# Splitting the dense layers' operands earlier and in smaller pieces in a CIN tower kernel

**Profiler page.** How to read it: one execution, slowest core, us unless ns; L and a number is a source line. 1 busy time by engine, 2 the same in 40 slices (tenths; PEclk the granted TensorE clock), 3 DMA queues, 4 the chain that set the end, 5 groups by cost and what they waited for, 6 DMA issues and landing times.

```text
span 1285.7 us, 20725 instructions
## 1 busy us (share of the span) xinstructions
PE 1253.3 (97%) x5482; PEld 935.4 (73%) x5482; DVE 1016.8 (79%) x2940; ACT 868.5 (68%) x2839; POOL 972.1 (76%) x843
## 2 busy tenths in 40 slices
PE   2999999999999999999999999999999999999999
PEld 1776777777787777777777777777778777777777
DVE  4888888888758888888856888888875888768983
ACT  3666777777647777777746777777754777657872
POOL 7778898888847888888856888888875888746640
PEclk9999999999999999999999999999999999999999
DMA  6423632223330233333212332222332122320200
GB/s 173 102 62 87 158 74 52 58 67 71 71 70 7 67 70 71 72 71 71 58 25 61 71 71 65 53 47 56 67 70 70 23 56 66 71 69 4 53 2 1
DMA packets 130302, 81.37 MB, mean 63 GB/s; under 512 B 91255, under 2 KB 98935, under 8 KB 130056
## 3 DMA queue, kind: packets, MB, share of 16 engines
q1 hardware_dynamic: 119794, 77.27, 25.1%
q0 software_dynamic: 10240, 2.64, 3.1%
q10 hardware_dynamic: 150, 0.12, 0.0%
HBM read 73.42 MB, written 3.94 MB: 60 GB/s over the span
## 4 chain that ended last, share of the span: by engine, by line
PE 89%; DVE 3%; POOL 2%; DMA 2%; ACT 2%; issue 1%; SPq 0%; ACTq 0%; DVEq 0%; POOLq 0%
PE x_ps L530 14%; PE y_dve L551 11%; PE y_dve L552 11%; PE y_act L551 10%; PE y_dve L553 10%; PE y_act L552 10%; PE y_act L553 10%; PE g_ps L582 5%; PE g_ps L568 3%; POOL e L450 2%; DVE partial L833 1%; ACT scaled L686 1%; DMA rotated<-e_rows 1%; POOL partial L490 1%; PE x_ps L568 1%
## 5 line engine op out<-in xcount | busy, mean ns | idle before, releaser
L686 ACT ACTIVATE scaled<-y_act,ec 128x128 f32<-128x128 f32 x2556 | 731.9, 372 | 368.3 <-PE y_act L553 367.3
L833 DVE SCALAR_TENSOR_TENSOR partial<-y_dve,ec,partial 128x128 f32<-128x128 f32 x2544 | 698.9, 340 | 220.6 <-PE y_dve L553 202.6
L490 POOL TENSOR_TENSOR partial<-partial,scaled 128x512 f32<-128x512 f32 x383 | 496.6, 1297 | 102.3 <-ACT scaled L686 76.3
L450 POOL DMA_INDIRECT e<-in_table,ids_all x320 | 306.2, 957 | 56.7 <-issue 23.6
L551 PE MATMUL y_dve<-k1h,x1h 128*128 128x512 f32 x641 | 324.8, 507 | 3.3 <-DVE partial L833 2.2
L551 PE MATMUL y_act<-k1h,x1h 128*128 128x512 f32 x639 | 282.6, 442 | 1.4 <-issue 1.2
L552 PE MATMUL y_dve<-k1l,x1h 128*128 128x512 f32 x641 | 251.4, 392 | 0.0
L553 PE MATMUL y_dve<-k1h,x1l 128*128 128x512 f32 x641 | 250.2, 390 | 0.0
L552 PE MATMUL y_act<-k1l,x1h 128*128 128x512 f32 x639 | 249.9, 391 | 0.0
L553 PE MATMUL y_act<-k1h,x1l 128*128 128x512 f32 x639 | 249.1, 390 | 0.0
L490 POOL TENSOR_TENSOR partial<-scaled 128x512 f32<-128x512 f32 x128 | 165.5, 1293 | 108.9 <-ACT scaled L686 102.5
(11 more groups left out here) (140 smaller groups left out, 629.5 us busy)
## 6 DMA issues: line engine op xcount, KB each, us to landing
rotated<-e_rows SPq DMA_DIRECT2D x93, 560.0 KB
rotated<-e_rows SPq DMA_DIRECT2D x93, 80.0 KB
e<-in_table,ids_all POOLq DMA_INDIRECT x320, 6.5
ebd<-ec SPq DMA_DIRECT2D x256, 10.0 KB
G<-in_k_t SPq DMA_DIRECT2D x5, 512.0 KB, 5.6
k<-in_k_t SPq DMA_DIRECT2D x1, 2560.0 KB, 16.2
e_rows<-e SPq DMA_DIRECT2D x31, 80.0 KB, 2.4
e_rows<-e SPq DMA_DIRECT2D x31, 40.0 KB, 2.8
```

What stands on the lines that cost most here:

```text
L450: pool.indirect_dma_start(e[n % 3][:, g * D:(g + 1) * D], None, table, bass.IndirectOffsetOnAxis(ap=ids_all[:, n, g:g + 1], axis=0))\
L490: nc.gpsimd.tensor_tensor(into, first, scaled[:, i % RING, :], ALU.add).then_inc(sum_step, 1)
L686: ins = nc.scalar.activation(scaled[:, i % RING, k * P:(k + 1) * P], y_act[i % YA][:, k * P:(k + 1) * P], ACT.Copy, scale=ec[n % 4][:, j, ...
L833: nc.vector.scalar_tensor_tensor(out=into, in0=y_dve[i % YD][:, k * P:(k + 1) * P], scalar=ec[n % 4][:, j, m:m + 1], in1=into if c else su ...
```

**Starting point.**

- time, median of 3 runs: 1286.56 us (1285.59 to 1286.76)
- time of the profiled execution: 1287.45 us
- its span: 1285.7 us
- PE busy: 1253.3 us, 97% of the span
- DVE busy: 1016.8 us, 79%
- ACT busy: 868.5 us, 68%
- POOL busy: 972.1 us, 76%
- PE share of the chain that ended last: 89%
- PE busy in 1170 to 1200 us: 30.00 of 30.00 us
- PE busy in 1200 to 1240 us: 37.59 of 40.00 us
- DVE busy in the same 40 us: 37.38 us
- DVE, low parts of z, third at 1204.19 us: 0.68, 0.69 (after 1.48 idle, released by ACT), 1.49 us
- DVE, low part of w1 (128x1536) at 1218.82 us: 1.76 us
- DVE, one chunk (4 operations): 1.12 us
- DVE, one merge (L845): 1.07 us

**Reference program.**

```python
e = stack([tbl_m[ids[:, m]] for m in range(40)], axis=1)      # 1024 samples x 40 fields x 16
x, sums = e, []
for k in (k0, k1, k2):                                        # (128,40,40), (128,128,40), (128,128,40)
    x = einsum('bhd,bmd,ohm->bod', x, e, k)
    sums.append(x.sum(-1))
z = concatenate(sums, axis=1)                                 # 1024 x 384
h = concatenate([z, dense_ctx], axis=1)                       # 1024 x 400
h = maximum(h @ W_top1 + b_top1, 0)                           # 400 x 512
h = maximum(h @ W_top2 + b_top2, 0)                           # 512 x 256
y = h @ W_top3                                                # 256 x 1
```

**Modification.** The six splits become eight for the first dense layer: the 128x1536 weight split is cut into three of 128x512. High parts (ScalarE) and low parts (VectorE) get slots of their own, the low part three or more chunks behind; they stand in blocks 108, 112, 116, 120, 122 and 123, none in the last quad (124 to 127). The low part of z is written over z itself and that of w1 over w1 itself; the high part of w1 takes the place that the low part of z had. SyncE starts the weights' loads before it waits to place quad 31's diagonal, w1 with a semaphore of its own, and GpSimd clears the context rows at block 120 instead of 122. The matmuls and the sizes of all else stay.

```diff
-        rotated_even = sb("rotated0", [P, GROUPS + 1, QC])
+        rotated_even, late_low = shared("rotated0", [P, GROUPS + 1, QC])
-        z = [sb(f"z{i}", [P, B]) for i in range(3)]
+        z, z_low = zip(*(shared(f"z{i}", [P, B]) for i in range(3)))
-        w1z_hi, w1z_lo = rows_late[:, 0:3 * H1], rows_late[:, 3 * H1:6 * H1]
+        w1z_hi, w1z_lo = pieces(G_half, 3, 3), pieces(late_low[:].rearrange("p g c -> p (g c)"), 0, 3)
-        z_lo = [pieces(G_half, 3, 3), [*pieces(k1h, 8, 2), *pieces(k1l, 0, 1)]]
+        z_lo = [[z_low[i][:, half * QC:(half + 1) * QC] for i in range(3)] for half in range(2)]
...
+                if n == QUADS - 2:
+                    sp.wait_ge(l1_step, GROUPS * (len(UNITS) - 1))
+                    sp.dma_start(w1z, w1[0:3 * P, :].rearrange("(k p) n -> p k n", p=P)).then_inc(w1_in, 16)
+                    sp.dma_start(w2s, w2.rearrange("(k p) n -> p k n", p=P)).then_inc(late_in, 16)
+                    sp.wait_ge(context_cleared, 1)
+                    for rows in CONTEXT_ROWS:
+                        sp.dma_start(w1d[rows, :], w1[3 * P:3 * P + DC, :]).then_inc(late_in, 16)
+                        sp.dma_start(dense[rows, :], dense_t).then_inc(late_in, 16)
                 if n + 1 < QUADS:
                     place_diagonal(n + 1)
...
-            sp.wait_ge(l1_step, GROUPS * (len(UNITS) - 1))
-            sp.dma_start(w1z, w1[0:3 * P, :].rearrange("(k p) n -> p k n", p=P)).then_inc(late_in, 16)
...
...
-        SPLITS = [*((z[i][:, 0:QC], z_hi[0][i], z_lo[0][i]) for i in range(3)), (w1z_flat, w1z_hi, w1z_lo),
+        SPLITS = [*((z[i][:, 0:QC], z_hi[0][i], z_lo[0][i]) for i in range(3)),
+                  *((w1z[:, i, :], w1z_hi[i], w1z_lo[i]) for i in range(3)),
                   (w1d, w1d_split, None), (dense, dense_split, None), (w2_flat, w2_hi, w2_lo), (w3s[:], w3_hi, w3_lo),
...
-        SPLITS_AT = {(BLOCKS - 7, 4): 0, (BLOCKS - 7, 7): 1, (BLOCKS - 6, 4): 2, (BLOCKS - 4, 4): 3, (BLOCKS - 4, 8): 4,
-                     (BLOCKS - 3, 4): 5}
+        HIGHS_AT = {(BLOCKS - 20, 2): 0, (BLOCKS - 16, 2): 1, (BLOCKS - 12, 2): 2, (BLOCKS - 8, 2): 3, (BLOCKS - 8, 6): 4,
+                    (BLOCKS - 6, 0): 5, (BLOCKS - 6, 4): 6, (BLOCKS - 5, 2): 7}
+        LOWS_AT = {(BLOCKS - 20, 5): 0, (BLOCKS - 16, 5): 1, (BLOCKS - 12, 5): 2, (BLOCKS - 8, 5): 3, (BLOCKS - 8, 9): 4,
+                   (BLOCKS - 6, 3): 5, (BLOCKS - 6, 8): 6, (BLOCKS - 5, 6): 7}
...
-                if (b, a) == (BLOCKS - JB - 2, 0):
+                if (b, a) == (BLOCKS - 2 * JB, 0):
                     pool.wait_ge(l1_step, GROUPS * (len(UNITS) - 1))
+                    pool.wait_ge(scalars_turned, len(UNITS) - 1)
                     nc.gpsimd.memset(context, 0.0).then_inc(context_cleared, 1)
...
-                    if (b, u) in SPLITS_AT:
-                        split(SPLITS_AT[b, u])
+                    if (b, u) in HIGHS_AT:      # ScalarE; on VectorE the same with LOWS_AT
+                        split(HIGHS_AT[b, u])
```

More of the change, by code:

```diff
@@ L226, in cin_tower @@
         b2s = sb("b2s", [P, F2])
-        rows_late = rotated_late[:].rearrange("p g c -> p (g c)")
         G_half = G_late[:, M1 * TB * BB:2 * M1 * TB * BB]
@@ L268, in cin_tower @@
         ids_in, k0_in, k2_in, late_in = sem("ids_in"), sem("k0_in"), sem("k2_in"), sem("late_in")
-        ids_first_in = sem("ids_first_in")
+        ids_first_in, w1_in = sem("ids_first_in"), sem("w1_in")
         k1_in = [sem(f"k1_in{part}") for part in range(CHUNKS // 2)]
@@ L330, in block_count @@
             return MC * (V_AT[b, ND[b] - 1] + 1)
-        LATE = 11 * 16
+        LATE = 10 * 16
         K1_PARTS = CHUNKS // 2
@@ L435, in _ @@
             sp.wait_ge(out_done, 16)
-        SPLITS = [*((z[i][:, 0:QC], z_hi[0][i], z_lo[0][i]) for i in range(3)), (w1z_flat, w1z_hi, w1z_lo),
+        SPLITS = [*((z[i][:, 0:QC], z_hi[0][i], z_lo[0][i]) for i in range(3)),
+                  *((w1z[:, i, :], w1z_hi[i], w1z_lo[i]) for i in range(3)),
                   (w1d, w1d_split, None), (dense, dense_split, None), (w2_flat, w2_hi, w2_lo), (w3s[:], w3_hi, w3_lo),
                   *((z[i][:, QC:2 * QC], z_hi[1][i], z_lo[1][i]) for i in range(3))]
-        SPLIT_W1, SPLIT_CONTEXT, SPLIT_W2, SPLIT_W3, SPLIT_Z = 4, 6, 7, 8, 9
-        SPLITS_AT = {(BLOCKS - 7, 4): 0, (BLOCKS - 7, 7): 1, (BLOCKS - 6, 4): 2, (BLOCKS - 4, 4): 3, (BLOCKS - 4, 8): 4,
-                     (BLOCKS - 3, 4): 5}
+        SPLIT_CONTEXT, SPLIT_W2, SPLIT_W3, SPLIT_Z = 8, 9, 10, 11
+        HIGHS_AT = {(BLOCKS - 20, 2): 0, (BLOCKS - 16, 2): 1, (BLOCKS - 12, 2): 2, (BLOCKS - 8, 2): 3, (BLOCKS - 8, 6): 4,
+                    (BLOCKS - 6, 0): 5, (BLOCKS - 6, 4): 6, (BLOCKS - 5, 2): 7}
+        LOWS_AT = {(BLOCKS - 20, 5): 0, (BLOCKS - 16, 5): 1, (BLOCKS - 12, 5): 2, (BLOCKS - 8, 5): 3, (BLOCKS - 8, 9): 4,
+                   (BLOCKS - 6, 3): 5, (BLOCKS - 6, 8): 6, (BLOCKS - 5, 6): 7}
         @block.gpsimd
@@ L618, in dense_layer @@
                 if layer == 0:
-                    factors = [(w1z_hi[:, i * H1 + f * P:i * H1 + (f + 1) * P], w1z_lo[:, i * H1 + f * P:i * H1 + (f + 1) * P],
+                    factors = [(w1z_hi[i][:, f * P:(f + 1) * P], w1z_lo[i][:, f * P:(f + 1) * P],
                                 z_hi[half][i], z_lo[half][i]) for i in range(3)]
@@ L717, in split @@
                 if n == 3:
-                    act.wait_ge(l1_step, GROUPS * len(UNITS))
+                    act.wait_ge(w1_in, 16)
+                if n == 6:
                     act.wait_ge(late_in, LATE)
-                if n == 8:
+                if n == 10:
                     act.wait_ge(z1_out, len(UNITS))
@@ L773, in _ @@
                 take_layer(done)
-                split(6 + done)
+                split(8 + done)
             take_gram(GRAMS - 1)
@@ L779, in _ @@
             act.wait_ge(z2_out, len(PARTIES))
-            split(9)
+            split(11)
             take_z(len(PARTIES) - 1)
             act.wait_ge(z_out, len(PARTIES))
-            split(10)
+            split(12)
             for done in range(JOBS_NEXT, len(JOBS)):
@@ L889, in _ @@
                             take_z1(v)
-                    if (b, u) in SPLITS_AT:
-                        split(SPLITS_AT[b, u])
+                    if (b, u) in LOWS_AT:
+                        split(LOWS_AT[b, u])
             merge(BLOCKS - 1)
@@ L908, in _ @@
                 take_layer(part)
-                split(6 + part)
+                split(8 + part)
             for part in range(JOBS_FIRST, JOBS_NEXT):
                 take_layer(part)
-            split(9)
-            split(10)
+            split(11)
+            split(12)
             for part in range(JOBS_NEXT, len(PARTS)):
```

**Estimate beforehand.** PE, busy 97% of the span, sets the end, so only its standing still can be won. 3.5 us won, 1.5 us kept, 2.0 us less: 1284.5 us, between 1282.9 and 1286.5.

**Outcome.** Change in run time: -0.3%.

| | before | after |
|---|---|---|
| median, 12 runs each | 1286.62 us | 1282.84 us |
| range of the runs | 1285.59 to 1288.19 | 1281.93 to 1284.93 |
| ratio, 95% interval | | 0.997 (0.9962 to 0.9978) |
| profiled execution, and its span | 1287.45, 1285.7 us | 1284.93, 1283.2 us |

The account below looks back on a forecast made before the run.

Parts of the forecast that it names:

- About 3.5 us is lost: PE from 1200 to 1240 us: four stops, 2.41 us shown, plus 0.16 and 0.11 us each, lose about 3.5 us.
- They should be free there: z parts and two thirds of w1, moved to blocks with first-layer work where DVE waits 1.12 us per chunk, cost nothing.
- the way to a slower kernel that had been feared: Blocks 108 to 120: five unabsorbed subtractions of 1.49 us delay PE 7 us, about 1289.5 us; slower by over 0.2%: 0.07.
- 1.5 us kept: Block 124: PE stops remaining, with restarts, after 4.6 us of DVE splits fall into blocks 122 and 123: about 1.5 us.
- DVE about 3 us behind: After the 2.27 us piece DVE lags about 3 us, giving PE stops of 1.0 and 0.3 us in block 124.
- the stepping: Blocks 122 and 123: DVE needs about 6.4 us a block against PE's 7.2, plus 4.6 us of splits; banks allow two chunks' lag.

**Why the prediction got the direction and missed the size.**

- **The main cause: VectorE was kept from its next chunk by splits in blocks that leave it little slack, and PE ran out of `y_dve` banks.** From PE's last first-layer matmuls to its first dense matmul the kernel took 50.64 us before and 46.92 us after. With all splits put back at the old slots, and the earlier loads and in-place buffers kept, it took 49.70 us, and 1286.46 us in all, which can't be told from the kernel before (ratio 1.0002, 0.9992 to 1.0012). So 2.78 of the 3.72 us go with the slots. The other 0.94 us goes with the last stop, which was 1.39 us with its restart in the kernel before and 0.37 us with the splits put back, behind a 1024-column subtraction of 2.27 and of 1.22 us. Part of VectorE's lateness was not work but waiting for GpSimd: with five of GpSimd's additions cut short and no split moved, the kernel before took 48.64 us for the same stretch.

- **"About 3.5 us is lost": right but for 0.2 us.** Four stops of 0.44, 0.25, 0.60 and 1.12 us, with 0.16 us hidden before each and 0.11 us of slower restart, make 3.5 us; measured were 3.72 us. Most of the rest is one stop too short for a bracket (0.18 us in all with its restart). One of the four, 0.51 us in all, was ScalarE's and not VectorE's: it follows the high part of w1, cast in one piece. Timeline of ACT before:

```profile
1217.29 1.49 ACT L723 CAST rotated_late<-rotated 128x1536 fp32r<-128x1536 f32 x1
```

- **"They should be free there", of the splits beside the first layer: right.** From quad 28's last first-layer matmuls to quad 31's it took 116.60 us before and 116.56 us after, with four splits more in it; the first z part, in block 108, took 1.97 us, and VectorE was waiting for PE again 3 us later. This also settles the way to a slower kernel that had been feared, low parts that are not absorbed in blocks 108 to 120: it didn't happen. Its price was also added up wrongly: 1286.6 and 7 less 3.5 us are 1290.1, not 1289.5 us.

- **"1.5 us kept": wrong, and this is the step that failed.** It is the price of the three low parts in blocks 122 and 123, put at 0.68 + 1.65 + 2.27 = 4.6 us of VectorE. They took 0.85 + 0.68 + 1.44 = 2.97 us, and PE didn't stop at all, so the whole loss was won back and not only 2.0 us of it. The 1.65 and 2.27 us had been read from the profile before as the price of the operation. They were its price while GpSimd was adding. Timeline of POOL before:

```profile
1222.50 1.28 POOL L490 TENSOR_TENSOR partial<-scaled 128x512 f32<-128x512 f32 x1 [0.77 <-ACT scaled L686]
1223.93 5.84 POOL L490 TENSOR_TENSOR partial<-partial,scaled 128x512 f32<-128x512 f32 x4
```

  The 16x512 subtraction was issued at 1222.68 us, the addition ended at 1223.78, the subtraction at 1224.33. The 16x1024 one was issued at 1228.58, the fourth addition ended at 1229.77, the subtraction at 1230.85. They ended 0.55 and 1.08 us after the addition, a little less than the 0.68 and 1.22 us that they take alone. With those additions cut to 8 columns and no split moved, the two took 0.68 and 1.22 us and the stretch fell from 50.64 to 48.64 us: 2.0 of the 3.72 us lost before were such waits. The remaining 1.72 us, the first stop and ScalarE's above all, was won by moving the splits.

- **The first stop has the same sign.** It follows the third z part, which took 1.49 us where the first two took 0.68 and 0.69. Timelines of DVE and POOL before:

```profile
1204.19 1.49 DVE L855 TENSOR_TENSOR G_late<-z,G_late 128x512 fp32r<-128x512 f32 x1
```

```profile
1200.95 4.17 POOL L490 TENSOR_TENSOR partial<-partial,scaled 128x512 f32<-128x512 f32 x3
```

  The last of these additions ended at 1205.12 us, the subtraction 0.56 us later. No run cut that addition, so how much of the first stop is such a wait is not shown.

- **The rule of this.** The Trainium skill's page "SBUF — State Buffer", section "SBUF: two separate sides", has VectorE and GpSimd share a pair of ports as an exclusive lock: a VectorE operation with two SBUF inputs and a GpSimd operation that reads SBUF exclude each other, and whichever starts first keeps the pair for the whole instruction. The traces agree in both directions: the subtraction of 1.65 us instead of 0.68, and an 8-column addition of 1.06 us instead of 0.20. The order is not read from the shown starts alone to a tenth of a us: in block 108 the subtraction waited (1.97 us) although the addition is shown starting 0.10 us after it. VectorE's chunks, which read `y_dve` from PSUM and one SBUF tensor besides a scalar per row, were not held up: two chunks took 2.16 us at 1226.38 us of the kernel before, while GpSimd was adding, and 2.16 us with those additions cut.

- **"DVE about 3 us behind", then stops of 1.0 and 0.3 us: not tested at that size, but the runs fit it.** 2.97 us of subtractions in the two blocks gave no stop. With two of them three slots earlier they were 0.86 + 0.68 + 2.08 = 3.62 us and gave one stop of 0.58 us; with the additions in progress cut there, 1.22 instead of 2.08 us, none. If each further us of subtraction costs PE one, 4.6 us give a stop of 0.58 + 0.98 = 1.56 us; that is an estimate from one point, and no run was that long. What the runs show to be wrong is what went into the stepping.

- **What stays open.** Whether a subtraction meets an addition is a matter of tenths of a us. The meetings repeat from trace to trace: the z part in block 108 took 1.95 to 1.97 us in all five traces that have it there. The 1024 columns took 2.27 and 2.28 us in two traces with the splits as before, and 1.22 us in both with w1 in three pieces in the last quad, where the addition began 0.20 us after the subtraction and not 0.11 us before it. So the 0.94 us goes with those kernels and not with one execution; which of their differences (loads, buffers, three pieces) moved the meeting was not separated. The earlier loads are needed for the early w1 splits; no run tells what they give by themselves. The kernel after has one trace; its 12 timed executions agree with it in size (3.78 and 3.72 us).

**What to carry to other kernels.**

When one engine sets the pace and another only has to keep up, put loose work where the first has something else to do. Give producer and consumer of such work slots of their own: VectorE stood idle 1.48 us for ScalarE's half of one split, twice as long as its own subtraction took (0.69 us); what this step gave by itself no run separates. Before a duration from a trace is used as a price, look at what the engine that shares its ports did at that moment; compare it with a row of the same operation and column count elsewhere (0.67 to 0.69 us for 512 columns here). And count which block an engine is in by its own timeline: GpSimd ran one to two blocks ahead of VectorE here, and two runs missed because they cut additions that were already over.

**What the runs showed that was not expected.**

- A subtraction on 16 rows takes as long as one on 128: 0.68 us for 16x512 and 0.67 to 0.69 us for 128x512, each without a GpSimd addition in progress.
- A subtraction over SBUF operands can nearly triple by waiting, and the trace shows the wait as part of its duration: 128x512 in 0.67 us and in 1.97 us in the same kernel.
- A stop of PE costs more than its bracket: a bracket of 0.44 us stands for 0.60 us between the starts, and the first matmul behind it takes 0.50 instead of 0.39 us, for another 0.11 us.
